# Graph layers on one core: six of the second layer's eight row blocks computed in pairs by Strassen's seven products

**Profiler page.** The page is one execution under the profiler, slowest core; times in us unless marked ns, Lnnn a source line. Parts: engine busy times, 40 slices in busy tenths (PEclk is TensorE's granted clock), DMA queues, the critical chain, the costliest instruction groups (busy, mean ns, idle before and its releaser), DMA issues.

```text
span 857.6 us, 15070 instructions
## 1 busy us (share of the span) xinstructions
PE 830.8 (97%) x5830; PEld 577.0 (67%) x5830; DVE 616.6 (72%) x1721; ACT 338.8 (40%) x427; POOL 30.5 (4%) x44
## 2 busy tenths in 40 slices
PE   6889999999999999999999999999999999999995
PEld 5766666666677767777777788885555555555585
DVE  3889976796797788689788796997455555555565
ACT  4899787766665565554544122221000000000000
POOL 1110000000000000000000000000000000000000
PEclk9999999999999999999999999999999999999999
DMA  8855999898989999999999998860211111111000
GB/s 307 269 188 172 281 301 317 262 317 244 283 254 312 244 263 241 285 259 265 252 252 228 229 188 169 168 130 10 50 41 25 32 44 25 31 44 25 26 26 26
DMA packets 198471, 151.87 MB, mean 177 GB/s; under 512 B 159872, under 2 KB 175872, under 8 KB 190208
## 3 DMA queue, kind: packets, MB, share of 16 engines
q1 hardware_dynamic: 198128, 150.65, 65.8%
q10 hardware_dynamic: 272, 0.26, 0.1%
HBM read 76.94 MB, written 35.91 MB: 132 GB/s over the span
## 4 chain that ended last, share of the span: by engine, by line
issue 89%; DVE 4%; PE 3%; ACT 2%; POOL 1%; DMA 1%; POOLq 0%; DVEq 0%; ACTq 0%
PE ps L510 1%; DVE mask L966 1%; PE ps L499 1%; DVE values L1043 1%; DVE mask L961 1%; PE ps L524 1%; ACT similar L774 1%; ACT square_junk L765 1%; DMA Ph<-in_L_gnn_W_dram 1%; ACT edges L784 0%; DVE exps_split L1073 0%; DVE Ph L1101 0%; POOL rstd L472 0%; DVE Pl L1101 0%; DVE mask L995 0%
## 5 line engine op out<-in xcount | busy, mean ns | idle before, releaser
L625 PE MATMUL ps<-values,Ph 128*128 128x257 f16 x1024 | 279.0, 272 | 1.7 <-ACT sums L849 1.7
L627 PE MATMUL ps<-values,Ph 128*128 128x256 f16 x1024 | 280.0, 273 | 0.0
L629 PE MATMUL ps<-values,Pl 128*128 128x257 f16 x1024 | 278.3, 272 | 0.0
L672 PE MATMUL ps<-mask,values 128*128 128x512 f16 x896 | 195.7, 379 | 0.4 <-DVE mask L995 0.4
L582 PE MATMUL ps<-similar 128*128 128x512 f16 (+2 forms) x864 | 188.0, 366 | 2.7 <-DVE exps_split L1073 2.7
L995 DVE TENSOR_SCALAR mask<-words 128x512 uint16<-128x512 uint16 (+1 forms) x544 | 127.6, 278 | 50.5 <-PE ps L672 46.3
L672 PEld LDWEIGHTS ps<-mask,values 128*128 128x128 f16 x896 | 87.6, 98 | 103.6 <-DVE mask L995 0.9
L822 ACT ACTIVATE ps<-ps,exp_bias 128x1024 f32<-128x1024 f32 (+5 forms) x80 | 76.1, 951 | 161.1 <-PE ps L582 161.1
L582 PEld LDWEIGHTS ps<-similar 128*128 128x128 f16 x864 | 82.7, 98 | 80.7 <-DVE exps_split L1073 3.8
L784 ACT ACTIVATE edges<-adj_in,minus_half 128x2048 uint8<-128x2048 int32 x64 | 128.6, 2010 | 16.8 <-DMA adj_in<-in_adj_dram 16.8
L1073 DVE TENSOR_TENSOR exps_split<-ps,exps_split 128x1024 f16<-128x1024 f32 (+5 forms) x80 | 84.3, 1054 | 62.4 <-ACT exps_split L833 61.9
(11 more groups left out here) (113 smaller groups left out, 566.7 us busy)
## 6 DMA issues: line engine op xcount, KB each, us to landing
adj_in<-in_adj_dram SPq DMA_DIRECT2D x64, 1024.0 KB, 6.6
kept_exps<-exps_split SPq DMA_DIRECT2D x112, 256.0 KB, 3.8
X<-in_x_dram SPq DMA_DIRECT2D x8, 512.0 KB, 5.0
out_dram<-similar SPq DMA_DIRECT2D x7, 512.0 KB, 2.9
mirror_in<-kept_exps SPq DMA_TRANSPOSE x130, 4.2
exps_split<-in_x_dram SPq DMA_DIRECT2D x4, 512.0 KB, 4.2
mirror_in<-in_x_dram SPq DMA_DIRECT2D x4, 512.0 KB, 4.9
kept_exps<-exps_split SPq DMA_DIRECT2D x6, 192.0 KB, 2.8
```

The source lines that it names most:

```text
L625: nc.tensor.matmul(out_ps[:, t, 0:D + 1], hi, row[:, 0:D + 1], start=first and kk == 0, stop=False, skip_group_check=True)
L627: nc.tensor.matmul(out_ps[:, t, 0:D], hi, row[:, LOW:LOW + D], start=False, stop=False, skip_group_check=True)
L629: last = nc.tensor.matmul(out_ps[:, t, 0:D + 1], lo, row[:, 0:D + 1], start=False, stop=end and kk == 1, skip_group_check=True)
L672: last = nc.tensor.matmul(ps[:, k, :], x1s[:, ds(jb, 1), at:at + P].rearrange("p o n -> p (o n)"), mask16[:, b, :], start=first and b == 0 ...
```

**Old kernel.**

- time, median of 3 runs: 860.45 us (859.35 to 862.93)
- the profiled execution's own time: 859.25 us
- its span: 857.6 us
- granted TensorE clock, mean: 0.998
- TensorE busy: 830.8 us (97%)
- VectorE busy: 616.6 us (72%)
- ScalarE busy: 338.8 us (40%)

**Reference program.**

```python
# x (4096, 256) f32, adj (4096, 4096) i32
# first layer: attention over the masked cosine similarity
Wh = x @ W.T
norms = norm(Wh, axis=1)
sim = Wh @ Wh.T / (norms * norms.T + 1e-8)
mask = (adj > 0) | eye(4096)
x = layernorm(x + softmax(where(mask, sim, -inf), axis=1) @ Wh)
# second layer: mean over the neighbours, and two products folded into M1, M2, bias
m = (adj > 0)
agg = m @ x / max(sum(m, axis=1), 1)
combined = concat([x @ W_self + b_self, agg @ W_nb + b_nb])
x = layernorm(x + relu(combined @ W_comb + b_comb))
```

**Change tried.** Row blocks 0 to 2 are each paired with 4 to 6. A pair's adjacency is a 2 x 2 matrix of parts (two row blocks by the two halves of the columns), the features another (upper and lower half of the rows by the two halves of the 256 features), and their product is made with seven products of parts (P1 to P7, one PSUM bank each) in place of eight. The sums of the parts of the features (T1 to T4) are made once, on VectorE and ScalarE, two of the four groups within the attention. The sums of the adjacency's parts (S1 to S4) are made on VectorE for each "duo", two column tiles of each half, eight duos to a pair, in three slots. Row block 3 comes first and block 7 last, both in the plain way. Afterwards the terms are added up, the features are finished tile by tile in one bank (two at the end), and the moments and normalisation of all blocks but the last run on ScalarE. The last block's transposed loads are issued ahead of the store of the fifth block in the order.

```diff
-X1_SCALE = 2048.0
+X1_SCALE = 512.0
+PAIRS = NS // 2 - 1
+DUOS = 8
+SLOTS = 3
+TERMS = ("P1", "P5", "P7", "P6", "P2", "P4", "P3")
+BLOCK_ORDER = (3, 0, 4, 1, 5, 2, 6, 7)
...
+            for q in range(NS - 1):
+                if q + 2 < NS - 1:
+                    transpose_x1(q + 2)
+                if q + 2 == NS - 2:
+                    transpose_x1(NS - 1)
+                store(q)
...
+                if name == "P3":
+                    return s[:, 3, c, :], (lower[:, P:D], lower[:, LOW + P:LOW + D])
...
+            def multiply(g, names=TERMS):
+                p, j = g // DUOS, g % DUOS
+                if p == 0:
+                    pe.wait_ge(t_split, j // 2 + 1)
+                pe.wait_ge(duo_edges, g + 1)
+                for name in names:
+                    bank = TERMS.index(name)
+                    if name in ("P5", "P7", "P6", "P3"):
+                        pe.wait_ge(duo_sums, 4 * g + 1 + ("P5", "P7", "P6", "P3").index(name))
+                    if g == 0 and bank in (2, 3):
+                        pe.wait_ge(agg_copied, 1)
+                    if p > 0 and j == 0:
+                        if bank < 4:
+                            pe.wait_ge(parts_kept if bank < 2 else parts_added,
+                                       {"P1": 2 * p - 1, "P5": 2 * p, "P7": 3 * p - 1, "P6": 3 * p - 2}[name])
+                        else:
+                            pe.wait_ge(agg_ready, 4 * (p - 1) + {"P2": 2, "P4": 3, "P3": 4}[name])
+                    for c in range(2):
+                        moving, halves = term(name, g, c)
+                        for h in range(2):
+                            last = nc.tensor.matmul(ps[:, bank, :], halves[h], moving,
+                                                    start=j == 0 and c == 0 and h == 0,
+                                                    stop=j == DUOS - 1 and c == 1 and h == 1, skip_group_check=True)
+                    if name == names[-1]:
+                        last.then_inc(duo_used, 1)
+                    elif j == DUOS - 1:
+                        last.then_inc(term_done, 1)
...
+            def features(n, bank=7):
+                since(pe, feat_sum, n if n < SUB * (NS - 3) else n - 1)
+                own_tile(n // SUB, n % SUB, bank)
+                pe.wait_ge(agg_copied, n // SUB + 1)
+                neighbour_tile(n // SUB, n % SUB, bank)
...
             aggregate_first()
+            multiply(0, ("P1", "P5", "P2", "P4", "P3", "P7", "P6"))
+            for g in range(1, PAIRS * DUOS):
+                multiply(g)
+                if g < 1 + SUB:
+                    features(g - 1)
+                if g >= DUOS:
+                    features(g - DUOS + SUB)
+            last_q = NS - 1
+            n = SUB * (NS - 2)
+            pe.wait_ge(parts_kept, 2 * PAIRS)
             aggregate_half(0, 0)
+            aggregate_half(0, 1)
+            pe.wait_ge(agg_ready, 4 * PAIRS)
+            for c in (2, 3):
+                features(n - 4 + 2 * (c - 2), 6)
+                features(n - 3 + 2 * (c - 2), 7)
                 aggregate_half(0, c)
+            features(n, 6)
+            features(n + 1, 7)
+            for t in range(SUB // 2):
+                own_tile(last_q, t, 4 + t).then_inc(own_first, 1)
             aggregate_half(1, 0)
+            features(n + 2, 6)
+            features(n + 3, 7)
+            aggregate_half(1, 1)
+            pe.wait_ge(feat_sum, n + 4)
+            for t in range(SUB // 2, SUB):
+                own_tile(last_q, t, 4 + t)
+            aggregate_half(1, 2, range(BITS // 2))
+            pe.wait_ge(agg_copied, NS)
+            pe.wait_ge(feat_b, n + 4 + 2)
+            for t in range(SUB // 2):
+                neighbour_tile(last_q, t, 4 + t)
+            aggregate_half(1, 2, range(BITS // 2, BITS))
+            aggregate_half(1, 3)
+            pe.wait_ge(agg_copied, NS + 1)
+            pe.wait_ge(feat_b, n + 4 + SUB)
+            for t in range(SUB // 2, SUB):
+                neighbour_tile(last_q, t, 4 + t)
...
+            def high_differences(b):
+                act.wait_ge(t_made, b + 1)
+                since(act, t_split, b)
+                for i, t in t_parts[b]:
+                    last = nc.scalar.mul(T[b][:, i:i + t.shape[1], 0, :, :], t, X1_SCALE)
+                last.then_inc(t_hi, 1)
...
+                    if s in (NS - 3, NS - 2) and c == 2:
+                        high_differences(s - (NS - 3))
...
+            def block_moments(q):
+                for t in range(SUB):
+                    act.wait_ge(feat_res, SUB * q + t + 1)
+                    last = nc.scalar.activation(square_junk[:, t * D:(t + 1) * D], feats[q % 2][:, t, :], ACT.Copy,
+                                                accum_out=total[:, t:t + 1])
+                last.then_inc(totals_done, 1)
+                act.wait_ge(totals_done, q + 1)
+                nc.scalar.mul(neg_mean[:], total[:], -1.0 / D).then_inc(mean_done, 1)
+                act.wait_ge(mean_done, q + 1)
+                for t in range(SUB):
+                    last = nc.scalar.activation(square_junk[:, t * D:(t + 1) * D], feats[q % 2][:, t, :], ACT.Square,
+                                                bias=neg_mean[:, t:t + 1], accum_out=gaps2[:, t:t + 1])
+                last.then_inc(gaps_done, 1)
+            def normalise_block(q):
+                act.wait_ge(shifted, q + 1)
+                for t in range(SUB):
+                    tile = feats[q % 2][:, t, :]
+                    last = nc.scalar.activation(tile, tile, ACT.Identity, bias=shift[:, t:t + 1], scale=rstd[:, t:t + 1])
+                last.then_inc(ln_done, 1)
...
+            act.wait_ge(t_split, 3)
+            keep_layer_operands(0, 1, 2, 0, SW)
+            high_differences(3)
+            finish_block(0)
+            for p in range(PAIRS):
+                keep_parts(p)
+                high_aggregates(p)
+                if p > 0:
+                    finish_block(2 * p)
+                if p < PAIRS - 1:
+                    finish_block(2 * p + 1)
+            block_moments(NS - 3)
+            act.wait_ge(feat_done, SUB * (NS - 2))
+            keep_layer_operands(NS - 1, 2, 0, 0, SW // 2)
+            normalise_block(NS - 3)
+            finish_block(NS - 2)
+            keep_layer_operands(NS - 1, 3, 2, SW // 2, SW)
...
+            def differences(b):
+                dve.wait_ge(ln_done, b + SUB + 1)
+                upper, lower = (X[:, SUB * i:SUB * (i + 1), :] for i in (b, b + SUB))
+                t1, t3, t2, t4 = (t[:, i, :, :] for _, t in t_parts[b] for i in range(t.shape[1]))
+                nc.vector.tensor_tensor(out=t1, in0=upper[:, :, P:D], in1=upper[:, :, 0:P], op=ALU.subtract).then_inc(t_first, 1)
+                nc.vector.tensor_tensor(out=t3, in0=lower[:, :, P:D], in1=upper[:, :, P:D], op=ALU.subtract)
+                dve.wait_ge(t_first, b + 1)
+                nc.vector.tensor_tensor(out=t2, in0=lower[:, :, P:D], in1=t1, op=ALU.subtract).then_inc(t_second, 1)
+                dve.wait_ge(t_second, b + 1)
+                nc.vector.tensor_tensor(out=t4, in0=lower[:, :, 0:P], in1=t2, op=ALU.subtract).then_inc(t_made, 1)
+            def low_differences(b):
+                dve.wait_ge(t_hi, b + 1)
+                for i, t in t_parts[b]:
+                    place = T[b][:, i:i + t.shape[1], :, :, :]
+                    last = nc.vector.scalar_tensor_tensor(place[:, :, 1, :, :], t, X1_SCALE, place[:, :, 0, :, :],
+                                                          ALU.mult, ALU.subtract)
+                last.then_inc(t_split, 1)
...
+                    if s in (NS - 3, NS - 2) and c == 1:
+                        differences(s - (NS - 3))
+                    if s in (NS - 3, NS - 2) and c == 2:
+                        low_differences(s - (NS - 3))
...
+            def prepare(g):
+                p, slot = g // DUOS, slot_of(g)
+                b, ch = g % DUOS // 2, g % 2
+                if g < SLOTS - 1:
+                    dve.wait_ge(attended, UPS * NS)
+                elif g == SLOTS - 1:
+                    dve.wait_ge(mask_used, BITS * NC)
+                else:
+                    dve.wait_ge(duo_used, g - SLOTS + 1)
+                rows = words[:, p:p + SUB + 1:SUB, :, :]
+                for j in range(2):
+                    last = bit_of(edge[slot][:, j, :, :, :], rows, 2 * ch, b + SUB * j)
+                last.then_inc(duo_edges, 1)
+                dve.wait_ge(duo_edges, g + 1)
+                (a11, a21), (a12, a22) = ([edge16[slot][:, j, i, :, :] for i in range(2)] for j in range(2))
+                s1, s3, s2, s4 = (S[slot][:, i, :, :] for i in range(4))
+                nc.vector.tensor_tensor(out=s1, in0=a21, in1=a22, op=ALU.add).then_inc(duo_sums, 1)
+                nc.vector.tensor_tensor(out=s3, in0=a11, in1=a21, op=ALU.subtract).then_inc(duo_sums, 1)
+                dve.wait_ge(duo_sums, 4 * g + 2)
```

(154 more changed lines are left out.)

249 lines of the change are left out of this document (143 added, 106 removed).

**Effect.** Faster: a run takes 1.6% less time than it did.

The changed kernel took 847.75 us in the median of four executions (841.51 to 851.87) against 859.9 us for the kernel before: ratio 0.9844, 95% interval 0.9812 to 0.9877. Six more executions on another occasion gave 846.3 us against 860.24 us, ratio 0.9822 (0.9797 to 0.9846). The profiled execution, 851.87 us with a span of 850.3 us, is the longest of all ten, so its attention is no typical one.

What follows compares the result with a forecast made beforehand. Behind the attention TensorE was taken as the limit. 860.45 us less 20.9 us of saved products plus 3.5 us of charges gave 843 us, range 838.5 to 850.

Steps and rivals of the forecast that it cites:

- TensorE is the limit, and 96 matmuls of 0.218 us make 20.9 us: Behind the attention: TensorE waited only 1.7 us from 380 us on, so 672 products for 768 save it 20.9 us.
- VectorE needs 4.1 us a duo for bits and sums and stays hidden: Row-block pairs: two bit operations and four sums; with features and combining 6.4 us, just behind TensorE's 6.1 plus 1.4 us.
- bit operations and sums at half the speed: Row-block pairs, the forecast's other side: a duo would cost VectorE 10.5 us against TensorE's 7.5, the time about 915 us.
- the moments having left VectorE for ScalarE: Second layer: the moments go to an idle ScalarE, so VectorE stays just behind TensorE; no separate size given.
- 3.5 us are given back in the second layer: Second layer: 2 us for the third group's subtractions ahead of bit operations, 1.5 us for first duos and changes of pair.
- the 2 us charged for the subtractions: Around the first block: four subtractions, under 3.9 us, precede needed bit operations while TensorE has 8 products, 1.7 us.
- The tail keeps its chain: End of the kernel: the tail's chain of operations stays as before; no time added or saved.
- The differences inside the attention cost nothing, since TensorE has units in hand: Attention: two groups of feature differences, each under 8 us, on VectorE busy seven to nine tenths; no charge in the sum.

**Why the prediction was right, and where it missed.**

The main cause of the gain is TensorE's saved work. Seven products of parts in place of eight spare 96 matmuls of 512 columns, and in the layer where TensorE sets the pace they came off the end almost whole: from its first product to the end the second layer fell from 272.9 us to 255.2 to 255.7 us. With the saved 96 matmuls put back (one of the seven products issued twice, all else as changed) that layer took 277.2 us and the kernel 864.28 us; 20.3 us of the growth lies in the pairs, where the products are.

**TensorE is the limit, and 96 matmuls of 0.218 us make 20.9 us.** Right. Put back they cost 20.3 us from the first pair to the end, where 0.9 us of another wait went away at the same time, so 0.21 to 0.22 us each. The whole layer grew by 21.8 us, but in that profile 1.7 us arose before the first pair, in a stretch at the lower clock (0.50 from 602 to 605 us). The Trainium skill, "TensorE: Matmul & The Clock Gate", section "Wait — 56ns, not 53.3ns?", states that a warm matmul starts 215.7 ns after the one before at 512 columns; the trace of the kernel before, at a granted clock of 1.00, has 163.6 us for 749, 0.218 us, in agreement.

**VectorE needs 4.1 us a duo for bits and sums and stays hidden.** Right: 0.687 us for 2048 elements and 0.692 us for 1024 make 4.1 us. In the second layer VectorE stood idle 14.6 us in one group of instructions alone, waiting for TensorE's feature products, and TensorE waited for VectorE 2.1 us at the first block and 1.3 us at the tail. The danger that the forecast named, bit operations and sums at half the speed, didn't come. The Trainium skill, "VectorE: DVE Perf Modes", section "The perf-mode tier table", puts `tensor_scalar` on bf16 in SBUF at four times the basic rate, 693 ns at 2048 elements, and `tensor_tensor` at twice, so that 1024 elements take as many cycles; the durations in the trace, for other 16-bit types, agree. The forecast also rests on the moments having left VectorE for ScalarE; no run leaves them on VectorE, so what that move is worth is not shown.

**3.5 us are given back in the second layer.** Right as a sum: 272.9 - 255.4 = 17.5 us where 20.9 - 3.5 = 17.4 us was forecast. At 0.218 us a matmul 3.4 us were given back. Of these the traces name 1.7 us of added wait for the masks around the third group of differences and 0.9 us at the first change of pair, where ScalarE copies the first term only after a normalisation. The rest, about 0.8 us, is no wait that the profile names. With the third group's subtractions moved behind the next eight bit operations the layer took 1.0 us less, and a wait of 0.8 us remained. That the 2 us charged for the subtractions came so near the 1.7 us is luck in part: they were bounded at 3.9 us and took 2.6, and TensorE was taken to have eight products in hand, 1.7 us, where it had four, about 0.9 us.

**The tail keeps its chain.** Right: TensorE's last wait is 1.3 us in both, and from the last feature products to the end of the span it took 857.6 - 848.66 = 8.9 us before and 850.3 - 841.35 = 8.9 us after.

**The differences inside the attention cost nothing, since TensorE has units in hand.** This step failed, and it is a term that the sum didn't have. Added alone to the kernel before, they cost 1.7 us (ratio 1.0025, interval 1.0004 to 1.0046); cut out of the changed kernel, they gave 1.8 us, which by itself isn't resolved. They take 5 us of VectorE for each group, in a stage where VectorE was already busy 86% of the time. In the changed kernel's first profile TensorE then waited 6.1 us for VectorE's masked exponentials between 440 and 560 us and lost about 1.7 us more at a granted clock of 0.83 over 10 us; in the kernel before there is no such wait. The stretch that holds the differences can be measured from a fixed instruction of VectorE's ahead of them to the first product of the second layer: 154.2 us in the kernel before and 154.2 us with the differences cut out, but 157.0, 157.4, 158.0 and 162.7 us in four profiles of kernels with them. Yet it is 154.8 us in the profile with the doubled product and 154.2 us in that of the kernel before with the differences. So they are hidden in some executions and not in others. That it depends on how the transfers of an execution fall is argued, not shown.

**What stays open.** 843 us was forecast, 847.75 and 846.3 us were measured. About 1.7 us of the 3 to 5 us is the differences. The remainder lies in the attention too, but no run ties it to a piece of the change. With the second layer at its measured length and 1.6 us between time and span, the median attention is 860.24 - 1.6 - 272.9 = 585.7 us before, 846.3 - 1.6 - 255.4 = 589.3 us changed, 844.48 - 1.6 - 255.3 = 587.6 us with the differences cut out, 845.59 - 1.6 - 254.4 = 589.6 us with the third group's subtractions moved, and 864.28 - 1.6 - 277.2 = 585.5 us with the doubled product (587.2 us if the 1.7 us at the lower clock is peculiar to its profile). The attention of the last two is, instruction for instruction, the changed one's. So it moves by 2 to 4 us in the median between kernels with the same code for it, and these two ran on one chip on the same occasion. Single profiles already differ at that fixed instruction, which starts at 430.5 us in the kernel before, at 429.9 and 430.5 us with the differences added and with the doubled product, and at 432.4 to 437.2 us in the other five. Part of this arises early: an operation of VectorE's that starts at 76.7 us in the kernel before is 0.8 to 2.5 us later in all the others. Part arises behind transfers: in the latest of them ScalarE waited 18.3 us for transfers between 100 and 440 us against 13.2 us before. Whether the place of the code or of the data in memory does it wasn't tried.

**What to carry to other kernels.**

Where one engine is busy without a gap, work taken off it shows almost whole at the end (17.5 of 20.9 us here). The length of that stage, read from its first instruction in one trace, tells it to about half a microsecond when the whole time moves by 8 us between executions. Read such a stage together with its granted clock: one short stretch at the lower level put 1.7 us into it. Work given to an engine that is 86% busy ahead of the limiting one isn't free even if its idle time would hold it: charge something. Putting it where that engine has half its time left may be better, but wasn't tried here. To learn whether an operation is hidden, put back or double the cost on the limiting engine and see whether it returns in full. When two executions differ, find an instruction ahead of the first change and compare its start; what is already lost there isn't the change's own instructions.

**What of the hardware was unexpected.**

The attention, whose instructions differ between the kernels only by the two groups of differences, ended at 584.1 to 585.2 us in three profiles and at 589.8 to 595.1 us in the other five. Waits for transfers to and from DRAM differ between them: ScalarE's for the kept exponentials from 100 to 440 us was 10.2 and 15.1 us in two profiles of the changed kernel, 18.3 us with the differences cut out and 13.2 us before. The one wait doesn't explain it all, since it was 11.1 us in a profile that was 2.3 us late at 430 us.

A short stall can cost more than itself. In the changed kernel's first profile the granted clock went from 1.00 to a mean of 0.83 over 10 us behind waits of 0.4 to 2.5 us. In the kernel with the doubled product it was 0.68 from 600 to 605 us behind a wait of 1.70 us, and the 64 products there took 1.7 us longer. The same wait of 1.70 us in four other profiles was followed by no such fall: the clock read 1.00 over the next 5 us.
